# State-space powers moved from VectorE to GpSimd, and six loads held back on SyncE

## The edit

Ten steps on VectorE become five and two GpSimd parts. Step 0 (the factor w) runs on VectorE at the start of layer 3, ahead of the first low half of the queries; steps 1 to 4 come after groups 0, 1, 2 and 2. GpSimd makes w^2 and w^4 and eight values V before its first low half of layer 3 (`pool_v`), and w^8, w^16, w^32 and eight values U in layer 4 (`pool_u`). A square is now five instructions in place of four. Layer 4's VectorE program loses its two steps. On SyncE, rows 4 and 5 wait for the deviations row of batch 0 to land, the small pack for that of batch 1, and the weights l0a, l0f, l1x go out one per batch in the loop.

```diff
--- before.py
+++ after.py
@@ -399,16 +399,22 @@
         for b in range(3):
             load_rows(e, b)
             load_T(e, b)
-        for b in range(3, RB):
-            load_rows(e, b)
-        g.load_small(e)
-        for name in ("l0a", "l0f", "l1x"):
-            e.dma_start(g.w[name], g.a[name]).then_inc(g.w_in[name].sem, 16)
+        load_rows(e, 3)
+        for b in range(3):
+            e.wait_ge(std_in[b].sem, 16)
+            if b == 0:
+                for i in range(4, RB):
+                    load_rows(e, i)
+            if b == 1:
+                g.load_small(e)
         for b in range(B):
             if b + 3 < B:
 
                 e.wait_ge(f["s_mm"].sem, f["s_mm"](NGS * (b + 1)))
                 load_T(e, b + 3)
+            if 1 <= b <= 3:
+                name = ("l0a", "l0f", "l1x")[b - 1]
+                e.dma_start(g.w[name], g.a[name]).then_inc(g.w_in[name].sem, 16)
             if b >= 2 and b + RB - 2 < B:
 
                 e.wait_ge(f["o_mm"].sem, f["o_mm"](b - 1))
@@ -1282,7 +1288,7 @@
 CG = [range(0, 4), range(4, 7), range(7, 10), range(10, NCH)]
 NCG = len(CG)
 
-S4_SLOTS = [3, 6, 7, 10, 10, 11, 12, 14]
+S4_SLOTS = [0, 1, 2, 2]
 
 
 def cross_attention(g, layer, pack, bias):
@@ -1356,6 +1362,8 @@
         eng.tensor_tensor(pl[k % 3][:, 0:n, :], pf[k % 2][:, 0:n, :], ph[k % 3][:, 0:n, :], ALU.subtract).then_inc(sem, 1)
 
     def pool(e):
+        if layer == 3:
+            g.s4["pool_v"](e)
         start_layer(g, e, layer)
         for k in range(NG):
             if not by_dve(k):
@@ -1404,6 +1412,8 @@
 
         v.tensor_tensor(g.xo, g.xo, piece(g, "small", bias, S), ALU.add).then_inc(f["x_bias"].sem, 1)
         e.wait_ge(f["x_bias"].sem, f["x_bias"](1))
+        if layer == 3:
+            g.s4["dve_steps"](e, 0)
 
         def q_low(i):
 
@@ -1470,7 +1480,7 @@
             if layer == 3:
                 for step, slot in enumerate(S4_SLOTS):
                     if slot == k:
-                        g.s4["dve_steps"](e, step)
+                        g.s4["dve_steps"](e, step + 1)
             if layer == 6 and k == 12:
                 g.s4["dve_sum"](e)
         add_out(NBLK - 2)
@@ -1730,9 +1740,6 @@
     def dve(e):
         v, ln = nc.vector, g.link["dve"]
         ln1["dve"](e)
-
-        for step in range(len(S4_SLOTS), g.s4["n_steps"]):
-            g.s4["dve_steps"](e, step)
         e.wait_ge(f["b_k"].sem, f["b_k"](1))
         v.tensor_copy(kT, g.ps[:, 1, :]).then_inc(f["b_kT"].sem, 1)
         e.wait_ge(f["b_s"].sem, f["b_s"](1))
@@ -1752,7 +1759,11 @@
         v.tensor_tensor(g.xo, g.xo, g.ps[0:S, 4, 0:D], ALU.add).then_inc(f["x_done"].sem, 1)
         e.wait_ge(f["x_done"].sem, f["x_done"](1))
 
-    return dict(sp=nothing, dve=dve, act=act, pe=pe, pool=nothing)
+    def pool(e):
+
+        g.s4["pool_u"](e)
+
+    return dict(sp=nothing, dve=dve, act=act, pe=pe, pool=pool)
 
 
 def layer_l1_moe(g):
@@ -2092,7 +2103,7 @@
     prod = [keep.take(LO * N).rearrange("p (l n) -> p l n", n=N) for _ in range(2)]
     diff = g.w["l1s"].rearrange("p (l n) -> p l n", n=N)
     f = flags(g, s4_pool=1)
-    f = steps(g, f, dve_s4="s4_arg s4_powers", act_s4="s4_dt s4_trig")
+    f = steps(g, f, dve_s4="s4_arg s4_factor s4_first", act_s4="s4_dt s4_trig")
 
     def act_dt(e):
         e.wait_ge(g.setup["small_in"].sem, g.setup["small_in"](16))
@@ -2123,11 +2134,12 @@
         s.activation(q["cs"], q["r2"], ACT.Sin).then_inc(f["s4_trig"].sem, 1)
 
     def square(ln, v, dst, src):
-        a, b = t1[:, 0, :], t2[:, 0, :]
+        a, b, c = t1[:, 0, :], t2[:, 0, :], t1[:, 1, :]
         v.tensor_tensor(a, src[0], src[0], ALU.mult)
-        ln(v.tensor_tensor(b, src[1], src[1], ALU.mult))
+        v.tensor_tensor(b, src[1], src[1], ALU.mult)
+        ln(v.tensor_tensor(c, src[0], src[1], ALU.mult))
         v.tensor_tensor(dst[0], a, b, ALU.subtract)
-        ln(v.scalar_tensor_tensor(out=dst[1], in0=src[0], scalar=2.0, in1=src[1], op0=ALU.mult, op1=ALU.mult))
+        ln(v.tensor_tensor(dst[1], c, c, ALU.add))
 
     def extend(ln, v, R, I, src, dst, w):
 
@@ -2148,11 +2160,8 @@
         if step == 0:
             e.wait_ge(f["s4_trig"].sem, f["s4_trig"](1))
             v.tensor_tensor(wr, q["er"], q["cs"], ALU.mult)
-            v.memset(Vr[:, LO - 1, :], 1.0)
-            v.memset(Vi[:, LO - 1, :], 0.0)
-            ln(v.tensor_tensor(wi, q["er"], q["sn"], ALU.mult))
-            v.tensor_copy(Vr[:, LO - 2, :], wr)
-            v.tensor_copy(Vi[:, LO - 2, :], wi)
+            v.tensor_tensor(wi, q["er"], q["sn"], ALU.mult).then_inc(f["s4_factor"].sem, 1)
+            e.wait_ge(f["s4_factor"].sem, f["s4_factor"](1))
             v.tensor_scalar(q["nr"], wr, -1.0, None, ALU.add)
             v.tensor_tensor(q["sn"], ar, ar, ALU.mult)
             ln(v.tensor_tensor(q["cs"], ai, ai, ALU.mult))
@@ -2175,27 +2184,35 @@
             ln(v.tensor_tensor(q["t2"], q["pr"], ai, ALU.mult))
         elif step == 4:
             ln(v.tensor_tensor(q["er"], q["er"], q["t2"], ALU.subtract))
-            ln(v.tensor_tensor(Ui[:, 0, :], q["er"], q["den"], ALU.mult))
-        elif step == 5:
-            square(ln, v, pw[0], w)
-            ln(extend(ln, v, Vr, Vi, slice(LO - 2, LO), slice(LO - 4, LO - 2), pw[0]))
-        elif step == 6:
-            square(ln, v, pw[1], pw[0])
-            ln(extend(ln, v, Vr, Vi, slice(LO - 4, LO), slice(LO - 8, LO - 4), pw[1]))
-        elif step == 7:
-            square(ln, v, pw[0], pw[1])
-            ln(extend(ln, v, Ur, Ui, slice(0, 1), slice(1, 2), pw[0]))
-        elif step == 8:
-            square(ln, v, pw[1], pw[0])
-            ln(extend(ln, v, Ur, Ui, slice(0, 2), slice(2, 4), pw[1]))
-        else:
-            square(ln, v, pw[0], pw[1])
-            extend(ln, v, Ur, Ui, slice(0, 4), slice(4, 8), pw[0]).then_inc(f["s4_powers"].sem, 1)
+            v.tensor_tensor(Ui[:, 0, :], q["er"], q["den"], ALU.mult).then_inc(f["s4_first"].sem, 1)
+
+    def pool_v(e):
+
+        p, ln = nc.gpsimd, g.link["pool"]
+        e.wait_ge(f["s4_factor"].sem, f["s4_factor"](1))
+        p.memset(Vr[:, LO - 1, :], 1.0)
+        p.memset(Vi[:, LO - 1, :], 0.0)
+        p.tensor_copy(Vr[:, LO - 2, :], wr)
+        ln(p.tensor_copy(Vi[:, LO - 2, :], wi))
+        square(ln, p, pw[0], (wr, wi))
+        ln(extend(ln, p, Vr, Vi, slice(LO - 2, LO), slice(LO - 4, LO - 2), pw[0]))
+        square(ln, p, pw[1], pw[0])
+        ln(extend(ln, p, Vr, Vi, slice(LO - 4, LO), slice(LO - 8, LO - 4), pw[1]))
+
+    def pool_u(e):
+
+        p, ln = nc.gpsimd, g.link["pool"]
+        e.wait_ge(f["s4_first"].sem, f["s4_first"](1))
+        square(ln, p, pw[0], pw[1])
+        ln(extend(ln, p, Ur, Ui, slice(0, 1), slice(1, 2), pw[0]))
+        square(ln, p, pw[1], pw[0])
+        ln(extend(ln, p, Ur, Ui, slice(0, 2), slice(2, 4), pw[1]))
+        square(ln, p, pw[0], pw[1])
+        ln(extend(ln, p, Ur, Ui, slice(0, 4), slice(4, 8), pw[0]))
 
     def pool(e, free):
 
         p, ln = nc.gpsimd, g.link["pool"]
-        e.wait_ge(f["s4_powers"].sem, f["s4_powers"](1))
         start_layer(g, e, free)
         for a in range(HI):
             ur, ui = (x[:, a:a + 1, :].to_broadcast([P, LO, N]) for x in (Ur, Ui))
@@ -2213,7 +2230,7 @@
         ln(v.tensor_scalar(g.s4k, g.s4k, 2.0, None, ALU.mult))
 
         ln(v.tensor_tensor(g.s4k[:, S - 1:S], g.s4k[:, S - 1:S], g.col("skip"), ALU.add))
-    return dict(act_dt=act_dt, dve_angle=dve_angle, act_trig=act_trig, dve_steps=dve_steps, n_steps=10, pool=pool, dve_sum=dve_sum)
+    return dict(act_dt=act_dt, dve_angle=dve_angle, act_trig=act_trig, dve_steps=dve_steps, pool_v=pool_v, pool_u=pool_u, pool=pool, dve_sum=dve_sum)
 
 
 def layer_l3_cross(g):
```

## The computation

```python
dt = jnp.exp(log_dt)
A = A_re + 1j * A_im
C = C_re + 1j * C_im
dtA = dt[:, None] * A
dC = C * (jnp.exp(dtA) - 1.0) / A
powers = jnp.exp(dtA[:, :, None] * jnp.arange(L))          # L = 64
K = 2.0 * jnp.einsum('dn,dnl->dl', dC, powers).real
...
# layer 3, the first 16-head cross-attention (weights l1x)
sim = jnp.einsum('bhid,bhjd->bhij', q, k) * SCALE
attn = jax.nn.softmax(sim, axis=-1)
out = jnp.einsum('bhij,bhjd->bhid', attn, v)
```

## Where the time went without the edit

| what | value |
| --- | --- |
| measured | 535.08 us |
| the profiled execution's own time | 533.93 us |
| its span on the slowest core (core 7) | 532.2 us |
| spans of the eight cores | 522.9 to 532.2 us |
| TensorE busy | 369.1 us (69%) |
| VectorE busy | 353.9 us (67%) |
| GpSimd busy | 197.3 us (37%) |
| chain that ended last, by engine | TensorE 43%, VectorE 36% |

### Its profile

How to read it: one execution, slowest core, us unless ns; L and a number is a source line. 1 busy time by engine, 2 the same in 40 slices (tenths; PEclk the granted TensorE clock), 3 DMA queues, 4 the chain that set the end, 5 groups by cost and what they waited for, 6 DMA issues and landing times.

```text
span 532.2 us, 7008 instructions; the slowest of 8 cores (522.9 to 532.2 us)
## 1 busy us (share of the span) xinstructions
PE 369.1 (69%) x2564; PEld 283.0 (53%) x2564; DVE 353.9 (67%) x848; ACT 192.0 (36%) x375; POOL 197.3 (37%) x160
## 2 busy tenths in 40 slices
PE   0887899998904154999967879999963522463367
PEld 0367889997702152468755745578752202462234
DVE  4675799877589976677893632656643499645444
ACT  1342345442214643456532044265522321002322
POOL 5412485778619900024331049953412006210000
PEclk9986899998967565999987599999985565555559
DMA  7992234000030000299300000000029000000000
GB/s 196 275 329 54 50 110 137 3 2 1 0 97 0 0 2 0 78 355 308 160 1 0 1 0 2 1 1 2 1 86 356 4 0 0 0 1 0 0 1 3
DMA packets 5908, 34.84 MB, mean 65 GB/s; under 512 B 1249, under 2 KB 2066, under 8 KB 5106
## 3 DMA queue, kind: packets, MB, share of 16 engines
q1 hardware_dynamic: 5104, 34.26, 20.2%
q10 hardware_dynamic: 770, 0.13, 0.2%
HBM read 34.25 MB, written 0.03 MB: 64 GB/s over the span
## 4 chain that ended last, share of the span: by engine, by line
PE 43%; DVE 36%; ACT 5%; issue 4%; POOL 2%; DVEq 0%; ACTq 0%; POOLq 0%
PE banks L803 4%; DVE room L2395 3%; PE banks L777 3%; PE banks L737 2%; DVE room L2392 2%; PE banks L1560 2%; PE banks L1564 2%; DVE room L1418 2%; PE banks L1561 2%; PE banks L1544 2%; PE banks L1785 1%; PE banks L1523 1%; PE banks L1686 1%; PE banks L1545 1%; PE banks L1546 1%
## 5 line engine op out<-in xcount | busy, mean ns | idle before, releaser
L1356 POOL TENSOR_TENSOR room<-room 128x768 bf16<-128x768 f32 (+1 forms) x24 | 40.7, 1698 | 104.7 <-ACT room L1395 78.1
L1418 DVE TENSOR_REDUCE room<-banks 128x1 f32<-128x512 f32 x64 | 34.8, 585 | 17.1 <-PE banks L1523 16.6
L1394 ACT ACTIVATE room<-banks 128x768 bf16<-128x768 f32 (+1 forms) x32 | 27.7, 865 | 38.2 <-PE banks L1546 36.7
L467 POOL TENSOR_TENSOR room<-room 128x1792 f32<-128x1792 f32 x7 | 23.5, 3358 | 23.8 <-ACT room L640 23.8
L283 ACT ACTIVATE sd<-mv,eps 64x1 f32<-64x1 f32 (+1 forms) x17 | 5.0, 295 | 71.3 <-DVE mv L259 71.3
L2306 PE MATMUL banks<-room 128*128 128x64 f32 x52 | 11.6, 423 | 26.6 <-POOL room L2469 19.8
L1560 PE MATMUL banks<-room,ctx_hi 128*97 128x256 bf16 x104 | 26.0, 284 | 5.8 <-DVE room L1429 5.8
L737 PE MATMUL banks<-room 97*128 97x128 f32 x208 | 27.9, 296 | 2.5 <-issue 2.1
L777 PE MATMUL banks<-room 98*128 98x128 f32 x208 | 29.4, 307 | 0.1
L737 PEld LDWEIGHTS banks<-room 97*128 97x128 f32 x208 | 27.1, 210 | 3.5 <-issue 3.5
L1544 PE MATMUL banks<-room,ctxT_hi 97*128 97x256 bf16 x104 | 28.9, 278 | 0.0
(11 more groups left out here) (552 smaller groups left out, 1002.4 us busy)
## 6 DMA issues: line engine op xcount, KB each, us to landing
room<-in_ctx_rows SPq DMA_DIRECT2D x10, 637.0 KB, 11.4
room<-in_moe SPq DMA_DIRECT2D x1, 6144.0 KB, 29.4
room<-in_ctx_T SPq DMA_DIRECT2D x9, 624.0 KB, 4.8
room<-in_moe SPq DMA_DIRECT2D x1, 4100.0 KB, 17.6
room<-in_l1s SPq DMA_DIRECT2D x1, 2048.0 KB, 9.6
room<-in_l1x SPq DMA_DIRECT2D x1, 1920.0 KB, 33.4
room<-in_l2x SPq DMA_DIRECT2D x1, 1920.0 KB, 33.8
room<-in_moe_b SPq DMA_DIRECT2D x1, 1024.0 KB, 19.6
```

The lines of the kernel that those rows point to most:

```text
L1356: eng.tensor_tensor(pl[k % 3][:, 0:n, :], pf[k % 2][:, 0:n, :], ph[k % 3][:, 0:n, :], ALU.subtract).then_inc(sem, 1)
L1394: s.activation(ph[k % 3][:, 0:n, :], S_[k % 2][0:KP, 0:n, :], ACT.Exp).then_inc(f["x_ph"].sem, 1)
L1418: v.tensor_reduce(pm[:, u // 4, u % 4:u % 4 + 1], unit_bank(b, u)[:, 0:n], AX.X, ALU.max).then_inc(f["x_red"].sem, 1)
```

## Timing with the edit

Change in run time: -1.3%.

The changed kernel took 524.62 us (median of 12 runs, 522.02 to 528.02), beside 532.8 us for the kernel before in the same comparison; the ratio is 0.987, 95% interval 0.9832 to 0.9909, or about 7 us less (5 to 9). The forecast was 527.5 us.

What follows compares the result with a forecast made beforehand. Layer 3 was taken as bound by TensorE until its last block, there by VectorE's program order. Terms: -9.2 - 1 + 3 + 0.5 - 1.5 = -8.2 us, taken as -7.5: 527.5 us, range 521.5 to 533.0.

Steps and rivals of the forecast that it cites:

- The two steps in the last block of layer 3: Layer 3's last block: without these two VectorE steps, idle time and half-clock loss both go, 4.8 + 4.4 = 9.2 us.
- TensorE's 4.8 us of idle time: Layer 3's last block: TensorE idle for 4.82 us until the copy and low half are done; expected to go.
- half-clock term: Layer 3's last block: about 8.8 us of catching up at half clock would need 4.4 at full clock; 4.4 us gained.
- Steps 1 and 2 ahead of block 1's row maximum: Layer 3: on the path ahead of that maximum, taking 3 to 3.5 us with waits behind GpSimd; charged 3 us.
- GpSimd's first part: Start of layer 3: 9 to 11 us, ending about when the first low half may start; cost up to 0.5 us.
- The second part: Layer 4: GpSimd's later powers fill its idle time there; no cost entered in the sum.
- dropping two steps there: Layer 4: the two VectorE steps dropped ran under TensorE's projection, so they give nothing.
- The normalisations: Layer 3, blocks 1 and 2: smaller steps taken out held up one normalisation in each, about 1 us together.
- further wait in the last block: Layer 3's last block: some gain lost again on another wait, so -7.5 us taken in place of -8.2.
- The loads at the start: Layer 0: TensorE waits 2.07 us before batch 1's keys; with the queue clear by then, 1.5 us back.

## Review

### Why the prediction came out, and which of its sizes did not

The kernel went from 532.8 to 524.6 us (ratio 0.987); the forecast was 527.5 us from 535.1, 1.4% less. The main cause is that two steps of the state-space powers (w^2 and w^4 with the values V) left VectorE's program in the last block of layer 3. (A block runs from one row maximum of VectorE to the next, the last one to the end of the layer.) This block fell from 27.94 to 20.16 us, 7.8 us; with these two steps alone left out of the kernel before it fell to 21.91, so 6.0 of the 7.8 us are theirs. The place of each loss was read rightly from the profile. Of the sizes, four were off by 0.4 to 1.7 us, 0.5 us was charged for something that cost nothing, and the errors nearly cancelled: that the total came so close is in part luck.

**The two steps in the last block of layer 3.** It was forecast that TensorE's 4.8 us of idle time and the half-clock stretch behind it would both go, 9.2 us. Both went. The idle time was sized rightly, 4.82 us on all cores. The half-clock term of 4.4 us was that of the slowest core, taken for all. Two cores of the kernel before, windows with the granted clock as the last number but two. Core 1:

```profile
271.14:276.14 5.00, 4.93 (x35) 4.16 (x36) 3.59 (x13) 0.01 (x1) 0.00 (x0) 0.66 0.02 3
276.14:280.20 4.06, 3.76 (x31) 2.98 (x29) 0.79 (x3) 2.79 (x3) 1.54 (x1) 1.00 0.00 0
```

Core 7:

```profile
272.24:277.06 4.82, 0.00 (x0) 0.03 (x1) 4.65 (x10) 1.51 (x2) 1.71 (x2) 0.83 0.00 0
277.06:282.00 4.94, 4.94 (x29) 3.78 (x30) 3.34 (x12) 0.00 (x0) 0.00 (x0) 0.50 0.01 3
282.00:286.00 4.00, 4.00 (x20) 3.18 (x18) 0.48 (x3) 2.80 (x3) 1.21 (x1) 0.55 0.00 0
```

Core 1 had full clock again within the 5 us behind the wait (0.66 in that window), core 7 still had 0.55 in the four us after them; the whole block took 27.1 to 29.5 us. By the granted clock half speed lasted 3.4 to 8.9 us behind the wait, so the term is 1.7 to 4.4 us, 2.7 in the median. In medians the block adds up, as an estimate: 4.8 us of idle time, 2.7 of half clock and 0.8 of a normalisation (below), less 0.4 that the changed kernel loses again because its clock is halved in the last 2 us of the block on five of eight cores (20.1 to 20.2 us there, 19.74 on the others): 7.9 us against the 7.8 measured.

**The loss was not VectorE's work in proportion.** The reasoning took the two steps' time as a fixed size. With only the first of them left out, the block took 22.2 us and the stall was gone, though 3.7 us of VectorE's work stayed. VectorE has 4.13 us to spare at this place when neither step stands there, and only what goes beyond that delays TensorE. What carried the two steps beyond it was in part GpSimd: three of their instructions ended within 0.3 us of the end of one of GpSimd's low halves (the subtractions behind the exponentials, 1.6 to 2.0 us each). Together these three took 4.4 us longer than their neighbours of the same shape, of the 10.4 us of both steps. The Trainium skill, GPSIMD Engine Reference, section 1 (Specifications), says that GpSimd shares its SBUF interfaces with VectorE and that instructions with two SBUF inputs contend; the trace agrees, with 128x64 products of 1.57 and 1.98 us that otherwise take 0.23.

**Steps 1 and 2 ahead of block 1's row maximum.** Charged at 3 us; measured 3.46 us in that stretch and 0.42 in the next. It was right that they lie on the path: with the four steps moved to groups 3, 6, 7 and 10 both stretches returned to 9.08 and 10.90 us and layer 3 fell by 3.6 us more. What was missed in the size is that this delay can lower the clock too: on core 0 TensorE sat idle for 2.99 us and then ran at a mean granted clock of 0.52 from 236.00 to 238.44 us. On seven of the eight cores the clock was halved there; the eighth (core 3) was idle for 2.89 us, kept full clock, and took 12.44 and 10.90 us for the two stretches, where the medians are 12.54 and 11.32. So the clock is worth about 0.5 us of the 3.9.

**GpSimd's first part.** The powers that GpSimd now makes at the start of layer 3 were forecast to end about when its first low half may start, at a cost of up to 0.5 us. Forecast at 9 to 11 us for 21 small instructions and four copies or fills, it is 22 and four and took 11.3 us (219.82 to 231.16). It ran until the first low half, which started 0.3 to 0.4 us later than before. The 0.5 us charged for that was not there: with the part in place, the low half as late and the four steps moved, the stretch from block 0's row maximum to block 1's took 9.08 us as before. The second part came with layer 4 0.2 us longer in the median (22.14 to 22.34), and dropping two steps there gave nothing, as forecast.

**The normalisations.** It was forecast that smaller steps of VectorE held up one in each of two blocks, 1 us together. They were worth 0.6 us in block 2 (12.69 to 12.09 us, given back to 12.68 when the steps returned there) and 0.8 in the last block, where TensorE's wait of 0.78 us for the normalisation was gone: 1.4 us. A third, of 1.38 us behind another of the steps, shows only when the two long steps are left out; in the kernel before the 4.82 us hid it. The 0.7 us allowed for a further wait in the last block was not a wait: the 0.4 us of clock named above is all that was lost.

**The loads at the start.** Holding back six loads on SyncE was forecast to bring 1.5 us, from one wait ahead of the second set of keys. That wait is worth 1.5 us (13.4 to 11.9 us between the first and second keys). But the row of standard deviations that the first keys need also landed earlier: the small transfer sent right behind it took 1.8 us in place of 5.4 on core 0 (2.1 and 5.4 in the median of the cores), and the first keys started 1.1 us sooner. Over the seven traces without and with the held loads, layer 0 took 134.1 and 131.5 us in the mean of their medians, 2.6 us. TensorE's wait ahead of the first keys, 0.42 us on the core that was read, was left out of the sum; on the other cores it was up to 2.3 us. With only the three weights held back the second keys came as early as with all six (11.9 us behind the first), and the first keys no sooner. The Trainium skill, DMA: Bandwidth & Descriptors, section "Queues, rings and completion order", says that a DMA engine takes packets from its queue rows in turn; the trace agrees so far that a small transfer from ScalarE is slowed by SyncE's rush (5.4 against 1.8 us) but lands at 29.9 us on core 0, long before the last load of the rush, at 42.3.

Added up by medians: 7.8 and 0.6 gained in layer 3, 3.9 lost there, 0.2 lost in layer 4, 2.6 gained in layer 0: 6.9 us, which is what the ratio of 0.987 gives.

### What to carry to other kernels

Filler work on an engine that is not the limit has to be placed by what stands behind it in that engine's program, and by how long that engine would wait there anyway: of ten steps two cost 6.0 us at one place, two others 3.9 at another, and the same two, moved three and five groups later, at most 0.6. Price a delay of TensorE as its idle time plus the half-clock stretch behind it, over all cores and not on the slowest alone, and look for the smaller waits that it hides. A small transfer that the first matmuls wait for is worth keeping clear of the rush of early loads, even when it has a queue of its own.

### What the runs showed of the hardware

- A 128x64 float product on VectorE (0.21 to 0.23 us) that meets a low half on GpSimd lasted up to 1.98 us, until the other had ended. What such encounters cost depends on when they fall: the same step of ten small instructions took 3.7 us in one kernel and 6.4 us in another.
- After 4.82 us without a matmul TensorE worked at half clock (1.2 GHz) on all 8 cores, from the first matmul or 0.3 us behind it, for 3.4 to 8.9 us. After 2.9 to 3.0 us without one in an earlier block of the changed kernel the clock was halved on seven of eight cores. With 1.64 us as the longest such time in the last block (one step left out) all eight kept full clock (2.4 GHz) until the last 0.3 us of the block.
- GpSimd's 128x64 product took 0.29 to 0.32 us, 128x128 0.46 and 128x256 0.73 us, with about 0.1 us between dependent ones: 26 small instructions in 11.3 us.
